# New engine orders, and identity products in TensorE's gaps of the attention stage

## The chip, the cores and the metric

The kernel runs on the 8 cores of one Trainium2 chip, four to a die. Every core works on its own 512 tokens and no core talks to another. The time is that of the device for one execution, in microseconds, of the slowest core. In a core, TensorE (PE) does matrix products, VectorE (DVE), ScalarE (ACT) and GpSimd (POOL) do elementwise work, and SyncE (SP) starts most transfers. Each engine works through its own queue in order; semaphores tie them together.

## The reference

One transformer layer on 4096 tokens of width 256, in F32:

```python
x = x + attn(layernorm(x))     # W_qkv, W_out, b_out; 16 heads of 16
x = x + ffn(layernorm(x))

# attn: per token, the heads attend to each other
scores = einsum('bshd,bsHd->bshH', q, k) / sqrt(16)
attn = einsum('bshH,bsHd->bshd', softmax(scores), v) @ W_out + b_out

# ffn: a shared expert (352 wide) and 16 routed experts of width 176
w = sigmoid(xt @ gate_w.T), best 2 of 4 groups, best 4 experts, divided by their sum
y = sum_e w_e * ((silu(xt @ W1_e.T) * (xt @ W3_e.T)) @ W2_e.T)
z = (silu(xt @ Ws1.T) * (xt @ Ws3.T)) @ Ws2.T
out = y + z
```

The attention is over the 16 heads of one token. All experts are computed for all tokens, with the weight `comb` being zero for those not picked.

## The kernel before

A core has four tiles (t = 0 to 3) of 128 tokens. Every large product is done in three parts: each operand is split into a part of type fp32r (`w_hi`, "hi") and the rest (`w_lo`, "lo"), and `product` (line 803) adds hi by hi, hi by lo and lo by hi, with two halves of the contraction each, thus six instructions. Plain F32 operands (`dots`, `attended`, `att_transposed`) need two instructions for one product.

The weights come in 25 transfers on SP's queue and are treated in 43 pieces of at most 512 columns. Pieces 0 and 1 are those of queries and keys, 2 of values, 3 of the output projection, 4 of the router, 5 to 42 of the FFN's seven groups (six pieces each for the first five groups, then five, then three). ScalarE makes the hi part of each piece (`split_piece`, line 227). The lo part is made on VectorE for the pieces in `LO_ON_VECTOR` (line 465) and on POOL for the others (line 411). Each engine takes its pieces in order.

The attention of tile t, in order of its dependence: `statistics`, `moments`, `variance` (DVE), `inverse_deviation` (POOL), `normalised` (DVE), `n1_transposed` (PE), `n1_hi` (ACT), `n1_lo` (DVE), `queries_keys` and `values` (PE), `queries_keys_out` and `values_out` (ACT), `qk_transposed` and `v_transposed` (DVE), `dots` (PE, 64 small instructions), `v_grouped` (PE), `values_grouped` (ACT), `maximum`, `shift`, `score_transposed` (DVE), `softmax_exp` (ACT), `attended` (PE), `divided` (DVE), `att_transposed` (PE), `att_hi` (ACT), `att_lo` (DVE), `projection` (PE), `residual` (DVE). Then the second norm with `n2_transposed`, `n2_hi`, `n2_lo`, then `router` (PE), `router_exp` (ACT) and the fifteen steps of `routing` (DVE), which yield `comb[t]`.

The FFN of a tile is seven groups; tick k = 7 t + group. Of one tick: `up(k, 0)` into bank `h1`, `silu(k)` (ACT) into `g`, `up(k, 1)` into bank `h3`, `gated(k)` (DVE), `g_transposed(k)` (PE), `g_split(k)` (ACT), `g_rest(k)` (DVE), `down(k)` (PE) into bank `y`. `up(k, 0)` waits for `silu(k - 1)`, `up(k, 1)` for `gated(k - 1)`. In the first tile `up` and `down` wait for the lo parts of their pieces too. `gated(0)` needs `comb[0]`. `finish(t)` adds the result and SP sends it out.

The order of all this on each engine is written out by hand, call after call, at the end of each engine's block (ACT from line 294, POOL from 426, DVE from 652, PE from 945). In these lists the attention of later tiles is placed between the ticks of the FFN of earlier ones. ScalarE loads a function table when it changes between silu and exp; copies need no change.

Of the kernel before, what the change touches and what calls it, by code (L numbers as in the profile page):

```python
# [26 lines left out]
P = 128  # L27
# [69 lines left out]
LO_ON_VECTOR = {1, 3, 11, 13, 22, 35}  # L97


def build(nc, x, weights, b_out, out):  # L100
    with ExitStack() as ctx:
# [119 lines left out]
        def _(act):  # L221
# [83 lines left out]
            softmax_exp(0)  # L305
            split_piece(16)
            n1_hi(1)
            split_piece(17, 18, 19, 20)
            n1_hi(2)
            split_piece(21)  # L310
            queries_keys_out(1)
            split_piece(22)
            n1_hi(3)
            split_piece(23)
            values_out(1)
            split_piece(24)
            att_hi(0)
            split_piece(25, 26, 27, 28, 29, 30)
            values_grouped(1)
            split_piece(31, 32, 33)  # L320
            softmax_exp(1)
            split_piece(34)
# [12 lines left out]
            g_split(0)  # L335
            silu(1)
            g_split(1)
            silu(2)
            softmax_exp(2)
            queries_keys_out(3)  # L340
            g_split(2)
            silu(3)
            n2_hi(1)
            g_split(3)
            silu(4)
            router_exp(1)
            g_split(4)
            silu(5)
            silu(6)
            g_split(5)  # L350
            att_hi(2)
            silu(7)
            g_split(6)
            values_out(3)
# [4 lines left out]
            softmax_exp(3)  # L359
            n2_hi(2)  # L360
            g_split(9)
            silu(10)
            router_exp(2)
            g_split(10)
            silu(11)
            values_grouped(3)
            g_split(11)
            silu(12)
            silu(13)
            g_split(12)  # L370
            att_hi(3)
            silu(14)
            g_split(13)
            g_split(14)
            silu(15)
            g_split(15)
            silu(16)
            n2_hi(3)
            g_split(16)
            silu(17)  # L380
            router_exp(3)
# [23 lines left out]
        def _(pool):  # L405
# [53 lines left out]
        def _(dve):  # L459
# [212 lines left out]
            score_transposed(0)  # L672
            normalised(0, 1)
            variance(0, 2)
            statistics(0, 3)
            moments(0, 3)
            variance(0, 3)
            split_piece(11)
            n1_lo(1)
            normalised(0, 2)  # L680
            split_piece(13)
            normalised(0, 3)
            n1_lo(2)
# [7 lines left out]
            shift(1)  # L691
            statistics(1, 0)
            score_transposed(1)
            moments(1, 0)
            variance(1, 0)
            split_piece(22)
# [12 lines left out]
            statistics(1, 1)  # L709
            shift(2)  # L710
            moments(1, 1)
            score_transposed(2)
            variance(1, 1)
            g_rest(1)
# [85 lines left out]
        def _(pe):  # L800
            mm = nc.tensor.matmul
# [336 lines left out]
```

## Time and profile before

| | us |
|---|---|
| median of 3 runs | 199.29 (199.19 to 200.67) |
| profiled execution | 199.24 |
| its span, slowest core (5) | 197.5 |
| spans of the eight cores | 195.3 to 197.5 |
| PE busy | 163.8 (83%) |
| VectorE busy | 114.1 (58%) |
| ScalarE busy | 84.3 (43%) |
| POOL busy | 56.7 (29%) |

All times in the rows are microseconds from the start of the span of that core, unless marked ns. Core 5 is meant where none is named. An engine's timeline gives start, duration, engine, line, operation, output, inputs and count, and in brackets how long the engine had been idle and what released it. Several records of one kind are merged into one row; its duration runs from the first start to the last end, and so holds the latency of the last one.

### The profile page before, as it was taken

What the parts mean: (1) busy time and instruction counts of PE and PEld (TensorE: products, weight loads), DVE (VectorE), ACT (ScalarE), POOL (GpSimd) and SP (SyncE); (2) the same over time, 40 slices, a digit from 0 to 9 for tenths busy, and PEclk for the clock granted to TensorE, in tenths of its full rate; (3) what the DMA queues carried; (4) which work ended last, traced back from release to release, by engine and by line L of the source; (5) the groups of instructions that cost most, each with busy time, mean ns of one, the idle gap of its engine ahead of it and who ended that gap; (6) DMA issues with size and microseconds to landing.
All of it is one profiled execution on the core that took longest, in us unless ns stands there. A gap on an engine that the chain in (4) does not pass through costs nothing.

```text
span 197.5 us, 3316 instructions; the slowest of 8 cores (195.3 to 197.5 us)
## 1 busy us (share of the span) xinstructions
PE 163.8 (83%) x1264; PEld 140.9 (71%) x1264; DVE 114.1 (58%) x305; ACT 84.3 (43%) x149; POOL 56.7 (29%) x61
## 2 busy tenths in 40 slices
PE   0264294889929997999999899999997998999982
PEld 0153183768718786999878789988886996888881
DVE  6416986786996894565498274627456423333441
ACT  0628767776934265542225754212255111222210
POOL 6359699929990097000000000001000000000000
PEclk9996558557975999999999999999999999999999
DMA  5999999940000000000000000000000000000000
GB/s 104 188 344 307 278 295 332 328 160 3 0 3 0 0 0 0 3 0 3 2 27 3 0 0 0 3 0 27 3 0 2 2 3 0 27 0 0 3 0 27
DMA packets 4784, 12.22 MB, mean 62 GB/s; under 512 B 640, under 2 KB 1920, under 8 KB 4768
## 3 DMA queue, kind: packets, MB, share of 16 engines
q1 hardware_dynamic: 4720, 11.88, 19.7%
q0 software_dynamic: 48, 0.13, 0.9%
q8 instruction: 10, 0.16, 0.3%
q14 instruction: 6, 0.05, 0.1%
HBM read 11.49 MB, written 0.52 MB: 61 GB/s over the span
## 4 chain that ended last, share of the span: by engine, by line
PE 70%; DVE 9%; ACT 8%; DMA 5%; issue 4%; SPq 2%; ACTq 0%; DVEq 0%
PE h L807 31%; PE y L941 19%; PE gps L924 6%; DMA loaded<-weights 5%; PE scores L807 5%; ACT L285 3%; PE scores L855 3%; PE pa L807 3%; PE ops L876 2%; ACT g L285 2%; SPq L206 2%; DVE work L530 1%; DVE work L548 1%; PE pa L818 1%; ACT w_hi L227 1%
## 5 line engine op out<-in xcount | busy, mean ns | idle before, releaser
L807 PE MATMUL h<-w_hi,xt 128*128 128x512 f32 (+2 forms) x224 | 67.8, 388 | 4.2 <-ACT g L285 4.1
L411 POOL TENSOR_TENSOR w_lo<-loaded,w_hi 128x512 fp32r<-128x512 f32 (+3 forms) x37 | 46.1, 1273 | 6.0 <-ACT w_hi L227 6.0
L807 PEld LDWEIGHTS h<-w_hi,xt 128*128 128x128 f32 x224 | 37.8, 191 | 11.6 <-ACT g L285 5.4
L292 ACT ACTIVATE g_hi<-gps 128x512 fp32r<-128x512 f32 (+2 forms) x28 | 15.4, 551 | 64.9 <-PE gps L924 64.9
L645 DVE TENSOR_TENSOR g_lo<-gps,g_hi 128x512 fp32r<-128x512 f32 (+2 forms) x28 | 17.7, 632 | 32.1 <-ACT g_hi L292 32.1
L807 PE MATMUL h<-w_lo,xt 128*128 128x512 f32 (+2 forms) x112 | 32.6, 372 | 0.0
L637 DVE SCALAR_TENSOR_TENSOR g<-g,comb,h 128x176 f32<-128x176 f32 (+6 forms) x88 | 25.1, 342 | 12.8 <-ACT g L285 9.2
L941 PE MATMUL y<-w_hi,g_hi 128*128 128x256 f32 (+1 forms) x100 | 28.7, 287 | 1.5 <-DVE g_lo L645 1.4
L941 PE MATMUL y<-w_lo,g_hi 128*128 128x256 f32 (+1 forms) x100 | 28.1, 281 | 0.0
L941 PE MATMUL y<-w_hi,g_lo 128*128 128x256 f32 (+1 forms) x100 | 28.1, 281 | 0.0
L227 ACT ACTIVATE w_hi<-loaded 128x512 fp32r<-128x512 f32 (+3 forms) x43 | 24.2, 606 | 6.1 <-DMA loaded<-weights 5.9
L417 POOL TENSOR_TENSOR rstd<-var,neg_half 128x1 f32<-128x1 f32 x8 | 4.8, 604 | 72.4 <-DVE var L500 72.4
L285 ACT ACTIVATE g<-h 128x512 f32<-128x512 f32 (+2 forms) x28 | 15.3, 546 | 20.7 <-PE gps L924 20.6
L807 PEld LDWEIGHTS h<-w_lo,xt 128*128 128x128 f32 x112 | 20.6, 191 | 3.5
L941 PEld LDWEIGHTS y<-w_hi,g_hi 128*128 128x128 f32 (+1 forms) x100 | 18.8, 188 | 3.4 <-DVE g_lo L645 2.5
L941 PEld LDWEIGHTS y<-w_lo,g_hi 128*128 128x128 f32 (+1 forms) x100 | 18.8, 188 | 0.7
L941 PEld LDWEIGHTS y<-w_hi,g_lo 128*128 128x128 f32 (+1 forms) x100 | 18.9, 189 | 0.0
L924 PE MATMUL gps<-ident,g 128*128 128x128 f32 (+1 forms) x100 | 15.9, 278 | 0.0
L807 PE MATMUL scores<-w_hi,nt 128*128 128x512 f32 (+1 forms) x32 | 11.5, 467 | 3.7 <-DVE nt L512 2.8
L924 PEld LDWEIGHTS gps<-ident,g 128*128 128x128 f32 (+1 forms) x100 | 12.1, 142 | 0.5
L807 PEld LDWEIGHTS scores<-w_hi,nt 128*128 128x128 f32 x32 | 7.8, 267 | 5.8 <-DVE w_lo L465 3.2
L855 PE MATMUL scores<-work 32*64 32x64 f32 x256 | 7.3, 269 | 5.3 <-DVE work L530 4.9
(93 smaller groups left out, 184.4 us busy)
## 6 DMA issues: line engine op xcount, KB each, us to landing
loaded<-weights SPq DMA_DIRECT2D x18, 512.0 KB, 17.3
loaded<-weights SPq DMA_DIRECT2D x4, 256.0 KB, 6.1
out<-xs SPq DMA_DIRECT2D x4, 128.0 KB, 1.7
xs<-x SPq DMA_DIRECT2D x1, 384.0 KB, 9.1
loaded<-weights SPq DMA_DIRECT2D x1, 192.0 KB, 15.7
xs<-x SPq DMA_DIRECT2D x1, 128.0 KB, 2.9
bias<-b_out POOLq DMA_DIRECT2D x1, 128.0 KB, 6.8
loaded<-weights SPq DMA_DIRECT2D x1, 128.0 KB, 19.9
```

Source lines behind the costliest of these rows:

```text
L206: sp.dma_start(loaded[k][:], weights[:, LOAD_AT[k]:LOAD_AT[k + 1]]).then_inc(load_in[k], 16)
L227: copy(w_hi[:, piece_cols(k)], unsplit(k), ACT.Copy).then_inc(piece_hi, 1)
L285: copy(g[:, :n], h1[:, :n], ACT.Silu).then_inc(silu_done, 1)
L292: copy(g_hi[:r, :n], gps[:r, :n], ACT.Copy).then_inc(ghi_done, 1)
L411: tt(w_lo[:, piece_cols(k)], unsplit(k), w_hi[:, piece_cols(k)].bitcast(F32), ALU.subtract).then_inc(piece_lo_p, 1)
L417: tt(rstd[:, i:i + 1], var[:, i:i + 1], neg_half[:], ALU.pow).then_inc(n_rstd[norm], 1)
L637: last = vec.scalar_tensor_tensor(g[:, c0:c1], g[:, c0:c1], comb[t][:, e:e + 1], h3[:, c0:c1], ALU.mult, ALU.mult)
L645: vec.tensor_tensor(g_lo[:r, :n], gps[:r, :n], g_hi[:r, :n].bitcast(F32), ALU.subtract).then_inc(glo_done, 1)
L807: last = mm(to, left(lp, k), right(rp, k), start=(n == 0 and k == 0), stop=(n == 2 and k == KD - 1))
L855: last = mm(scores[64 * u:64 * u + 64, at:at + ROWS64], qkvt[quarter, 0, four, :], qkvt[quarter, 1, four, :], start=True, stop=True)
L924: last = nc.tensor.transpose(gps[:r, j * P:(j + 1) * P], g[:, j * r:(j + 1) * r], ident[:])
L941: last = mm(y[:, :D], gp[:r, rows], wp[:r, w], start=(grp == 0 and j == 0 and m == 0), stop=(grp == GROUPS - 1 and j == c - 1 and m == 2), ...
```

## The change

Four things change and nothing else.

1. `LO_ON_VECTOR` shrinks from six pieces to three (0, 2, 8), so POOL makes 40 lo parts rather than 37.
2. The order lists of ScalarE, POOL, VectorE and PE are new, in the attention of all tiles and in the FFN's ticks up to about 20.
3. PE gets a function `filler(count)`: `count` plain F32 products of the identity (128 by 128) with itself, repeated to 512 columns, written to bank `h1`, which nothing reads before `up(0, 0)` overwrites it.
4. 17 such products stand in PE's list: 4 ahead of `n1_transposed(0)`, 2 behind it, 1 behind `values(0)`, 5 behind `v_grouped(0)`, 1 behind `n1_transposed(1)`, 1 behind `values(1)`, 1 behind `att_transposed(0)`, 2 behind `v_grouped(1)`. None waits for anything but PE's own queue.

The diff, cut to the parts that the text speaks of:

```diff
-LO_ON_VECTOR = {1, 3, 11, 13, 22, 35}
+LO_ON_VECTOR = {0, 2, 8}
...
+            def filler(count):
+
+                for _ in range(count):
+                    mm(h1[:], ident[:], ident[:, None, :].broadcast_to([P, 4, P]), start=True, stop=True)
+
...
```

PE, up to the first products of tick 1:

```diff
             pe.wait_ge(consts, 3)
 
+            filler(4)
             n1_transposed(0)
+            filler(2)
             queries_keys(0)
             values(0)
+            filler(1)
             dots(0)
             v_grouped(0)
+            filler(5)
+            attended(0)
             n1_transposed(1)
-            attended(0)
+            filler(1)
+            n1_transposed(2)
             queries_keys(1)
-            n1_transposed(2)
+            n1_transposed(3)
             values(1)
-            n1_transposed(3)
+            filler(1)
             att_transposed(0)
+            filler(1)
             dots(1)
             projection(0)
             v_grouped(1)
+            filler(2)
             queries_keys(2)
             values(2)
             n2_transposed(0)
             attended(1)
+            router(0)
             up(0, 0)
-            router(0)
             up(0, 1)
+            dots(2)
             up(1, 0)
             att_transposed(1)
-            dots(2)
-            v_grouped(2)
-            projection(1)
             g_transposed(0)
             up(1, 1)
+            projection(1)
...
```

ScalarE, up to the second silu:

```diff
-            split_piece(0, 1)
+            split_piece(0)
             n1_hi(0)
-            split_piece(2, 3, 4, 5)
+            split_piece(1, 2)
             queries_keys_out(0)
-            split_piece(6)
             values_out(0)
-            split_piece(7, 8, 9, 10, 11)
+            split_piece(3, 4, 5, 6)
             values_grouped(0)
-            split_piece(12, 13, 14, 15)
+            split_piece(7, 8, 9, 10)
             softmax_exp(0)
+            split_piece(11, 12, 13)
+            n1_hi(1)
...
             n2_hi(0)
-            split_piece(35)
             queries_keys_out(2)
-            split_piece(36)
             values_out(2)
-            split_piece(37)
+            split_piece(30)
+            router_exp(0)
+            split_piece(31, 32)
             silu(0)
-            router_exp(0)
-            split_piece(38, 39)
+            split_piece(33, 34, 35, 36)
             att_hi(1)
-            split_piece(40, 41, 42)
-            values_grouped(2)
             g_split(0)
             silu(1)
+            split_piece(37, 38, 39, 40, 41, 42)
             g_split(1)
             silu(2)
             softmax_exp(2)
+            n2_hi(1)
+            g_split(2)
+            router_exp(1)
+            silu(3)
...
```

POOL:

```diff
             inverse_deviation(0, 0)
-            split_piece(0, 2)
+            split_piece(1)
             add_bias(0)
-            split_piece(4, 5, 6, 7, 8)
+            split_piece(3, 4, 5, 6)
             inverse_deviation(0, 1)
-            split_piece(9, 10)
+            split_piece(7)
             inverse_deviation(0, 2)
             add_bias(1)
-            split_piece(12)
             inverse_deviation(0, 3)
             add_bias(2)
-            split_piece(14)
             add_bias(3)
-            split_piece(15, 16, 17, 18, 19, 20, 21)
+            split_piece(9, 10, 11, 12, 13, 14, 15)
             inverse_deviation(1, 0)
-            split_piece(23, 24, 25, 26, 27, 28, 29, 30, 31, 32, 33, 34)
+            split_piece(16, 17, 18, 19, 20, 21, 22, 23, 24, 25, 26)
             inverse_deviation(1, 1)
-            split_piece(36, 37, 38, 39, 40, 41, 42)
+            split_piece(27, 28, 29, 30, 31, 32, 33, 34, 35, 36, 37, 38, 39, 40, 41, 42)
```

VectorE, around the first tiles:

```diff
             normalised(0, 0)
-            split_piece(1)
+            split_piece(0)
             n1_lo(0)
-            split_piece(3)
+            split_piece(2)
             qk_transposed(0)
+            v_transposed(0)
             statistics(0, 1)
-            v_transposed(0)
             moments(0, 1)
+            maximum(0)
+            shift(0)
+            variance(0, 1)
             statistics(0, 2)
-            maximum(0)
-            variance(0, 1)
-            shift(0)
+            score_transposed(0)
             moments(0, 2)
...
             normalised(1, 0)
             n2_lo(0)
+            qk_transposed(2)
+            routing(0, *range(15))
             divided(1)
-            qk_transposed(2)
-            v_transposed(2)
-            routing(0, *range(15))
-            att_lo(1)
             gated(0)
             maximum(2)
-            residual(1)
+            att_lo(1)
             g_rest(0)
             gated(1)
+            residual(1)
             statistics(1, 1)
...
```

## Rows read from the trace of the kernel before

**Rows 1.** Cores: span and mean granted TensorE clock, slowest core.

```profile
core 5: 197.5 us, clock 0.913
```

**Rows 2.** Page, slices: granted TensorE clock in tenths, 40 slices, core 5.

```profile
PEclk9996558557975999999999999999999999999999
```

**Rows 3.** Stretches: length, busy PE, PEld, DVE, ACT, POOL; clock, DMA, GB/s.

```profile
16.50:30.00 13.50, 8.79 (x111) 6.96 (x111) 11.46 (x21) 9.63 (x18) 11.96 (x12) 0.51 0.99 293
...
35.80:39.70 3.90, 3.78 (x71) 3.48 (x72) 2.51 (x3) 2.96 (x6) 3.86 (x4) 0.50 1.01 321
...
57.10:64.00 6.90, 4.42 (x16) 3.96 (x16) 5.12 (x13) 1.87 (x2) 2.05 (x2) 0.51 0.00 0
64.00:193.00 129.00, 124.14 (x892) 109.08 (x890) 68.60 (x216) 45.74 (x79) 10.09 (x10) 1.00 0.01 4
```

**Rows 4.** PE's timeline, core 5.

```profile
5.81 0.66 PE L818 MATMUL pa<-ident,xn 128*128 128x128 f32 x2 [5.81 <-DVE xn L507]
9.29 1.19 PE L807 MATMUL scores<-w_hi,nt 128*128 128x512 f32 x2 [2.82 <-DVE nt L512]
...
17.50 2.35 PE L855 MATMUL scores<-work 32*64 32x64 f32 x64 [4.31 <-DVE work L530]
...
25.13 1.98 PE L876 MATMUL ops<-work,vg 128*64 128x64 f32 x32
27.04 1.22 PE L807 MATMUL scores<-w_hi,nt 128*128 128x512 f32 x2
...
35.83 2.35 PE L855 MATMUL scores<-work 32*64 32x64 f32 x64 [0.60 <-DVE work L530]
...
45.54 0.69 PE L818 MATMUL pa<-ident,xm 128*128 128x128 f32 x2
...
47.55 0.73 PE L807 MATMUL h<-w_hi,xt 128*128 128x512 f32 x2
...
52.63 0.68 PE L887 MATMUL pa<-perm,att 128*128 128x128 f32 x4
53.24 1.48 PE L855 MATMUL scores<-work 32*64 32x64 f32 x64
...
59.58 0.80 PE L807 MATMUL pa<-w_hi,at 128*128 128x256 f32 x2 [4.27 <-DVE at L516]
...
61.02 1.05 PE L924 MATMUL gps<-ident,g 128*128 128x128 f32 x4
```

**Rows 5.** ScalarE's timeline, core 5, around the first copy of queries and keys.

```profile
14.36 0.63 ACT L227 ACTIVATE w_hi<-loaded 128x512 fp32r<-128x512 f32 x1 [0.94 <-DMA loaded<-weights]
14.90 0.58 ACT L241 ACTIVATE work<-scores 128x512 f32<-128x512 f32 x1
```

**Rows 6.** VectorE's timeline, core 5.

```profile
15.51 1.94 DVE L530 STREAM_TRANSPOSE work<-work 128x512 f32<-128x512 f32 x2 [1.48 <-ACT work L241]
...
19.92 1.22 DVE L543 TENSOR_REDUCE top<-scores 128x16 f32<-128x1024 f32 x1 [1.00 <-PE scores L855]
```

**Rows 7.** Table loads: those of the silu line, and ScalarE's timeline.

```profile
L285 ACT ACT_TABLE_LOAD  x7: 1283/1283/1283, 49.0 to 150.5; - x7
...
50.90 1.28 ACT L278 ACT_TABLE_LOAD   x1
52.19 0.18 ACT L278 ACTIVATE sig<-pa 128x16 f32<-128x16 f32 x1
```

**Rows 8.** Page, costliest groups (first row); waits of all engines (second row).

```profile
L807 PE MATMUL h<-w_hi,xt 128*128 128x512 f32 (+2 forms) x224 | 67.8, 388 | 4.2 <-ACT g L285 4.1
...
PE h L807 <- ACT g L285: 4.1, 5, 1.2
```

**Rows 9.** PE's timeline, core 0.

```profile
25.45 1.98 PE L876 MATMUL ops<-work,vg 128*64 128x64 f32 x32 [0.93 <-ACT work L264]
27.36 1.22 PE L807 MATMUL scores<-w_hi,nt 128*128 128x512 f32 x2
...
29.12 0.64 PE L807 MATMUL scores<-w_hi,nt 128*128 128x512 f32 x2
```

More of the change, by code:

```diff
@@ L690, in _ @@
             residual(0)
-            shift(1)
             statistics(1, 0)
-            score_transposed(1)
             moments(1, 0)
             variance(1, 0)
-            split_piece(22)
+            shift(1)
+            score_transposed(1)
             normalised(1, 0)
             n2_lo(0)
+            qk_transposed(2)
+            routing(0, *range(15))
             divided(1)
-            qk_transposed(2)
-            v_transposed(2)
-            routing(0, *range(15))
-            att_lo(1)
             gated(0)
             maximum(2)
-            residual(1)
+            att_lo(1)
             g_rest(0)
             gated(1)
+            residual(1)
             statistics(1, 1)
+            moments(1, 1)
+            variance(1, 1)
             shift(2)
-            moments(1, 1)
+            v_transposed(2)
             score_transposed(2)
-            variance(1, 1)
+            normalised(1, 1)
             g_rest(1)
-            split_piece(35)
             gated(2)
-            normalised(1, 1)
+            n2_lo(1)
+            g_rest(2)
+            routing(1, *range(15))
+            gated(3)
             qk_transposed(3)
-            g_rest(2)
-            gated(3)
-            n2_lo(1)
             g_rest(3)
             gated(4)
-            routing(1, *range(15))
+            divided(2)
             g_rest(4)
             gated(5)
-            divided(2)
+            att_lo(2)
             gated(6)
             g_rest(5)
-            att_lo(2)
-            gated(7)
-            g_rest(6)
             residual(2)
@@ L736, in _ @@
             variance(1, 2)
+            normalised(1, 2)
+            gated(7)
+            g_rest(6)
+            n2_lo(2)
             v_transposed(3)
@@ L740, in _ @@
             gated(8)
-            normalised(1, 2)
+            g_rest(8)
+            gated(9)
+            routing(2, *range(15))
+            g_rest(9)
+            gated(10)
             maximum(3)
@@ L744, in _ @@
             score_transposed(3)
-            g_rest(8)
-            gated(9)
-            n2_lo(2)
-            g_rest(9)
-            gated(10)
-            routing(2, *range(15))
             g_rest(10)
@@ L755, in _ @@
             divided(3)
+            g_rest(12)
             gated(13)
-            g_rest(12)
-            att_lo(3)
             gated(14)
             g_rest(13)
+            att_lo(3)
+            finish(1)
             residual(3)
             statistics(1, 3)
-            finish(1)
+            g_rest(14)
             moments(1, 3)
             variance(1, 3)
-            g_rest(14)
+            gated(15)
             normalised(1, 3)
-            gated(15)
             g_rest(15)
+            n2_lo(3)
             gated(16)
-            n2_lo(3)
+            routing(3, *range(15))
             g_rest(16)
             gated(17)
-            routing(3, *range(15))
             g_rest(17)
@@ L979, in _ @@
             up(2, 1)
-            queries_keys(3)
             up(3, 0)
+            n2_transposed(1)
             down(1)
             g_transposed(2)
+            router(1)
             up(3, 1)
-            n2_transposed(1)
+            down(2)
             up(4, 0)
-            down(2)
+            v_grouped(2)
+            queries_keys(3)
+            attended(2)
             g_transposed(3)
             up(4, 1)
-            router(1)
+            up(5, 0)
             down(3)
-            up(5, 0)
             g_transposed(4)
             up(5, 1)
-            attended(2)
+            att_transposed(2)
             down(4)
@@ L999, in _ @@
             up(6, 1)
-            att_transposed(2)
+            projection(2)
             up(7, 0)
@@ L1004, in _ @@
             g_transposed(6)
-            projection(2)
+            n2_transposed(2)
+            values(3)
             up(8, 0)
-            values(3)
             down(6)
@@ L1010, in _ @@
             up(8, 1)
-            dots(3)
             up(9, 0)
@@ L1015, in _ @@
             up(9, 1)
-            n2_transposed(2)
+            router(2)
             up(10, 0)
@@ L1020, in _ @@
             up(10, 1)
-            router(2)
+            dots(3)
             up(11, 0)
@@ L1025, in _ @@
             up(11, 1)
-            v_grouped(3)
+            up(12, 0)
             down(10)
-            up(12, 0)
             g_transposed(11)
             up(12, 1)
-            attended(3)
+            v_grouped(3)
             down(11)
             up(13, 0)
+            attended(3)
             g_transposed(12)
             up(13, 1)
-            att_transposed(3)
             up(14, 0)
@@ L1040, in _ @@
             g_transposed(13)
-            projection(3)
+            att_transposed(3)
             up(15, 0)
             down(13)
+            projection(3)
             g_transposed(14)
@@ L1048, in _ @@
             g_transposed(15)
+            n2_transposed(3)
             up(16, 1)
-            n2_transposed(3)
             up(17, 0)
+            router(3)
             down(15)
```

52 lines of the change are left out of this document (21 added, 31 removed).

## Prediction, made before the changed kernel was run

> **What bounds the kernel now.** I read the spans of the cores first. Core 5 is the slowest [rows 1], and its profiled execution took 199.24 us for a span of 197.5 us, so 1.7 us lie around the span. The sum below is made against this 199.24, which stands within 0.1 us of the median of 199.29.
>
> The page's slices come next [rows 2]. The granted clock of TensorE (PE) sinks to about half twice in the first quarter and is full after it. The table of stretches gives the sizes [rows 3]. From 64 to 193 us PE is busy 124.1 of 129 us at full clock, which is 2.4 GHz. From 16.5 to 30 us the clock is 0.5, which is 1.2 GHz. It is so again at 35.8 to 39.7, and from 57.1 to 64. So the FFN part is bound by PE's own work, and everything ahead of it is a latency chain. What can be won is how early PE reaches the dense part, plus the hole at 55 to 64 us.
>
> PE's timeline shows the chain on core 5 [rows 4]: `n1_transposed(0)` at 5.81, `queries_keys(0)` at 9.29, `dots(0)` at 17.50, `attended(0)` at 25.13, `queries_keys(1)` at 27.04, `dots(1)` at 35.83, `n2_transposed(0)` at 45.54, `up(0, 0)` at 47.55, then `projection(1)` at 59.58 after a wait of 4.27 us, and `g_transposed(0)` at 61.02. The table of waits names what still stops PE later: `up` waiting for ScalarE's silu, 4.1 us in total [rows 8].
>
> **The price of the low clock.** Dots cost 2.35 us at 35.83 and 1.48 at 53.24 [rows 4]. Two fp32r products of 512 columns took 0.64 us at the high rate [rows 9] and one alone has a mean of 0.39 [rows 8], so they start 0.23 to 0.25 apart. Six make 1.4 us, which is `queries_keys` high; low it is 2.6. `queries_keys(0)` was low too, though the record shows no level before 16.5 us. Its two `w_hi` products took 1.19 us against 0.73 for the same shape in `up` [rows 4].
>
> **The fillers.** One is a plain F32 product of 512 columns, and the trace has none. The nearest row is `att_transposed`: F32, 128 columns, two instructions each, four instructions in 0.68 us; with about 0.3 for one alone their spacing is 0.11 to 0.14 [rows 4]. Four times the columns gives 0.44 per instruction at the shorter of these, 0.88 per filler high, 1.75 low. The lower bound is the spacing of an fp32r product of 512 columns, 0.23: 0.46 per filler high, 0.9 low. I take the upper value, since operand type and weights are those of this row. (The Trainium skill, "Perfetto Trace Analysis", Engine Utilization, halves the array's output rate for FP32_LOW_HIGH; as an estimate from that page an F32 instruction of 512 columns takes 0.43 us, 0.85 per filler; with it the sum stays, and without it the lower bound would ease the first two gaps by 1 to 2 us.)
>
> Do they raise the clock? On core 0 PE ran `attended(0)`, which is F32 too, at the low rate from 25.45, then fp32r products, and within that unbroken run the pair at 29.12 took 0.64 us where the pair at 27.36 took 1.22 [rows 9]. So F32 products did not hinder the rise. Against it: on core 5 PE was busy 3.78 of the 3.9 us from 35.8, over half of it 32-row dots, and stayed at 0.50 [rows 3]. The fillers are 128 by 128, so I put them with core 0. A full clock then comes some 3 to 6 us after the first filler.
>
> There are 17 fillers, all ahead of `up(0, 0)`. The order is strict on PE's queue, so a filler that is longer than its gap delays all that follows.
>
> **Step 1, to `queries_keys(0)`: a small loss.** The identity is there at 1.5 us. Four fillers, two or three low and the rest high, end at 6.7 to 7.7, so `n1_transposed(0)` is 1 to 2 us later than 5.81. ScalarE now does `n1_hi(0)` before it splits piece 1, and that piece's lower half goes to POOL: 0.4 + 0.55 + 1.26 us after the transpose. `queries_keys(0)` starts at 9.5 to 10.5, middle 10.0, against 9.29. The two fillers of this gap (1.75 high) are hidden under that chain; at the low clock they are 3.5 and push it out by another 1.
>
> **Step 2, to `dots(0)`: gain 3.5.** In before, `queries_keys_out(0)` stood behind a split that waited for its load until 14.36, though its product was done at 12 [rows 5]. It now stands ahead of pieces 3 to 6. From 10.0: product 1.4, copy 0.58, two transposes on VectorE (DVE) 1.94 [rows 6], so `dots(0)` at 14.0 against 17.50.
>
> **Step 3, to `queries_keys(1)`: gain 3.8.** Dots 1.4, then `maximum`, `shift`, `score_transposed` at 1.22, 1.22, 1.25, small ones 0.4, exp 1.04 (the first of these is in [rows 6]): `attended(0)` at 20.5 against 25.13. The five fillers (4.4) run from 15.8 to 20.2, just inside. Then 1.1 for `attended`, 0.35 for the transpose, 0.38 and 0.42 for `n1_hi` and `n1_lo`: 23.2 against 27.04.
>
> **Step 4, to `dots(1)`: 28.9 against 35.83.** Product 1.4, `divided(0)` 1.7 and `n1_lo(3)` 0.41, `qk_transposed(1)` 1.92, and about 0.3 of hand-overs. The fillers here are single ones in gaps that DVE ends.
>
> **Step 5, to `n2_transposed(0)`: 36.0 against 45.54.** Dots 1.4, `maximum` 1.22, `residual` 0.42, `statistics` 0.42, small ones 0.3, `shift` 1.22, `score_transposed` 1.23, `normalised(1, 0)` 0.9 (0.41 alone, 1.37 in the row, with POOL at work). `queries_keys(2)` and `values(2)`, which end before it, cost 2.1 where they cost 4.2. `split_piece(22)` (0.68) is gone from DVE's chain. POOL now has pieces 9 to 15 ahead of `inverse_deviation(1, 0)`: 7 at 1.26 from 24.6 end at 33.4, a microsecond before it is wanted.
>
> **Step 6, to `up(0, 0)`.** 0.35, then `attended(1)` 1.1, then `router(0)` 0.6, which has moved ahead: 38.1 against 47.55.
>
> **Step 7, to `g_transposed(0)`.** DVE sets it: after `n2_lo(0)` at 37.2 comes `qk_transposed(2)` 1.95, then the fifteen steps of `routing(0)`, 6.7 us in before, from the end of the router's exp at 52.4 [rows 7] to `att_lo(1)` at 59.1, the releaser of `projection(1)` at 59.58 [rows 4], then `divided(1)` 1.65 and `gated(0)` 0.9: 48.4 against 61.02. PE idles about 3.6 us here, waiting for `att`, so the hole of 4.27 is shifted and hardly shorter. The clock may fall again.
>
> Gain to here 12.6. Of PE's work `v_grouped(2)` 0.45 and `projection(1)` 0.7 are still to do, minus 1.15. The 3.4 us that `g_transposed(0)` and `up(1, 1)` took low, 61.02 to 64.4, are 1.85 high; I count half of the 1.6, plus 0.8.
>
> **Step 8, later.** Router and softmax exps are grouped: before has seven table loads ahead of silus, of 1.28 us each [rows 7], and six ahead of exps; the new order has five and four. PE's five waits for silu follow such loads; with a third of them gone 1 to 1.4 us come back, I take 1.0. (The Trainium skill, "ScalarE: Activation LUTs", What ACT_TABLE_LOAD costs, adds a drain of 1.38 us to each; the rows disagree, as exp starts 0.01 us after its load ends [rows 7]. By the page the four loads would free 10.6 us of ScalarE, by the rows 5.1, and PE's share would double to 2.) POOL gets three pieces more, 3.8 us. It finishes its last one near 73, by 27 to 42 at 1.26 after `inverse_deviation(1, 1)` at 53; `up(5, 0)` wants piece 36 at 68.5 and it is there at 65.7. That cover gone, each microsecond of POOL is one of PE.
>
> **Sum.** 197.5 - 12.6 + 1.15 - 0.8 - 1.0 = 184.2; with 1.7 around it 186.0 us. This is 6.7% less than 199.24.
>
> **Rivals.**
> (a) Forecast, 62%: clock high through most of the stage, 183 to 190.
> (b) Clock high only in parts, 18%: in the stretch of dots and transposes at 14 to 16 us it falls back, as it stayed low under dots at 35.83. Then two of the five fillers are low (+1.8), the first six cost 2 more, and dots, projection and `queries_keys(2)` of the second round cost 2.5 more: about 192.
> (c) Data or supply bound, 8%: POOL's pieces or DVE's routing come later and half of step 7 and all of step 8 are lost: about 195.
> (d) The other side, 8%: products of the identity with itself don't raise the clock. Place: PE's queue. Six fillers at 1.75 put `queries_keys(0)` at 12.3; five more (8.8) put `attended(0)` at 30 against 25.13, `queries_keys(1)` at 34.3, and two more `up(0, 0)` at 57.5, 10 us late. The reorder returns about 3.5: 206. It decides once the five take over 7 us, that is, if four of the five run low.
> (e) The two cancel, 4%: 197 to 201. The reorder gives 5 and half the fillers' low cost takes it.
>
> So faster by over 1% holds (a), (b), (c), which is 88%; I keep 86%, within 1% 5%, slower 9% (1% is about what a measurement of this kernel can tell from no change). The range that holds 8 in 10 takes (a) and (b): 182 to 193.
>
> **What would show it.** Right: the granted clock at full by 8 us and through most slices to 47; `h<-ident` pairs at 0.88 us; `dots(0)` near 14, `attended(0)` near 20.5, `n2_transposed(0)` near 36, `g_transposed(0)` near 48.4; five table loads ahead of silus. Wrong: fillers near 1.7 us past 8 us, PE work waiting behind a filler with its inputs ready, `up` in the first tile waiting for `w_lo` from POOL, or a hole after `up(1, 0)` longer than 4 us.

## The result and the profile after

The median is 190.87 us (4 runs, 190.11 to 191.66) against 199.37 for the kernel before in the same session. The ratio is 0.957 (0.951 to 0.964), so 4.3% is gained where 6.7% was forecast. The profiled execution took 190.49 us. Ratios are formed without slow executions, in which a die or single cores ran longer than the rest; the two kernels below that hold POOL back had four such among twelve, at 202.26 and 916.98 us and at 205.38 and 205.53 us, and whether holding POOL has a part in them is open.

Cores of the kernel after (span and mean granted TensorE clock), answering to [rows 1]:

```profile
core 0: 188.7 us, clock 0.982
core 1: 184.4 us, clock 0.997
...
die 0 (median of its cores): 186.2 us, clock 0.987
die 1 (median of its cores): 186.3 us, clock 0.985
```

The page's slices, to be held against [rows 2], and its row of the fillers:

```profile
PEclk9996999999789999999999999999999999999999
...
L821 PE MATMUL h<-ident 128*128 128x512 f32 x34 | 19.0, 690 | 1.6 <-POOL ident L425 1.6
```

The low clock is gone from most of the attention stage. Two short falls are left on core 0, near 16 and near 50 us. The whole program now ends at 184.4 us on core 1, which had neither fall in the two stretches measured below, and at 188.7 on core 0, which had both. The first fall is on three cores (0, 4 and 5), the second on every core but core 1, with a granted clock of 0.51 to 0.66 from 49.3 to 52.5 us. The forecast of the span was 184.2.

PE's timeline of the kernel after, core 0, the rows that answer to [rows 4]:

```profile
1.57 5.43 PE L821 MATMUL h<-ident 128*128 128x512 f32 x8 [1.57 <-POOL ident L425]
...
9.60 0.70 PE L798 MATMUL scores<-w_hi,nt 128*128 128x512 f32 x2 [0.67 <-issue]
...
13.90 1.48 PE L851 MATMUL scores<-work 32*64 32x64 f32 x64 [1.09 <-DVE work L524]
...
16.21 5.72 PE L821 MATMUL h<-ident 128*128 128x512 f32 x10
21.86 1.15 PE L872 MATMUL ops<-work,vg 128*64 128x64 f32 x32
...
24.57 0.71 PE L798 MATMUL scores<-w_hi,nt 128*128 128x512 f32 x2
...
30.79 1.48 PE L851 MATMUL scores<-work 32*64 32x64 f32 x64 [0.28 <-DVE work L524]
...
38.24 0.38 PE L809 MATMUL pa<-ident,xm 128*128 128x128 f32 x2
...
40.32 0.71 PE L798 MATMUL h<-w_hi,xt 128*128 128x512 f32 x2
...
49.41 1.22 PE L883 MATMUL pa<-perm,att 128*128 128x128 f32 x4 [3.08 <-DVE att L561]
50.42 1.06 PE L920 MATMUL gps<-ident,g 128*128 128x128 f32 x4
...
72.73 0.66 PE L920 MATMUL gps<-ident,g 128*128 128x128 f32 x4 [1.61 <-DVE g L631]
```

And two of the same rows on core 1:

```profile
16.07 4.46 PE L821 MATMUL h<-ident 128*128 128x512 f32 x10
20.88 1.15 PE L872 MATMUL ops<-work,vg 128*64 128x64 f32 x32 [0.35 <-ACT work L264]
```

Both rounds of dots now cost 1.48 us. Five fillers take 4.46 us on core 1 and 5.72 on core 0, where `attended(0)` starts a microsecond later for it. The last row of core 0 is a wait that the forecast did not have: `g_transposed` of a later tick waits for `gated`, which waits for the routing of tile 1. On the other seven cores this wait is 0.4 us.

Stretches of the kernel after (busy time of PE, PEld, DVE, ACT, POOL with counts, granted clock, DMA share, GB/s), core 0:

```profile
15.50:19.50 4.00, 4.00 (x9) 2.10 (x9) 3.96 (x6) 3.00 (x7) 2.85 (x4) 0.60 1.01 324
...
49.40:52.60 3.20, 3.19 (x12) 2.90 (x13) 2.60 (x5) 1.47 (x4) 0.00 (x0) 0.51 0.00 0
50.42:188.70 138.28, 129.55 (x917) 113.06 (x916) 75.81 (x222) 48.02 (x86) 20.81 (x19) 0.99 0.02 5
```

Core 1:

```profile
15.50:19.50 4.00, 4.00 (x24) 2.03 (x15) 3.75 (x5) 3.77 (x8) 3.95 (x6) 1.00 0.99 314
...
49.40:52.60 3.20, 3.20 (x19) 2.72 (x18) 3.02 (x10) 3.20 (x8) 0.00 (x0) 1.00 0.00 0
...
48.49:184.40 135.91, 128.43 (x916) 112.12 (x916) 74.75 (x222) 47.98 (x86) 21.17 (x20) 1.00 0.02 5
```

Core 0's clock was 0.60 in the first spell, though PE was busy all through it, and 0.51 behind the wait of 3.08 us for `att`. In the latter spell it did 12 matrix instructions where core 1 did 19. The last row of either core is all that follows its `g_transposed(0)`. The same stretch of the kernel before, core 5, from its own `g_transposed(0)` on:

```profile
61.02:197.50 136.48, 128.09 (x907) 112.36 (x906) 70.83 (x221) 47.99 (x80) 10.09 (x10) 0.99 0.01 5
```

What ends PE's idle time, core 0 of the kernel after (total, times, longest):

```profile
PE h L798 <- ACT g L285: 2.3, 3, 1.2
PE y L937 <- DVE g_lo L639: 1.9, 4, 0.9
PE gps L920 <- DVE g L631: 1.6, 1, 1.6
```

`up` waiting for silu fell from 4.1 us [rows 8] to 2.3, but the last row has come up.

### The profile page after: what moved, and what is told of

It is laid out like the page before. It is cut to its first block, busy times and chain, and to the rows that moved or that the text cites. A ratio compares the mean times of both kernels' runs of the same rounds, so it can differ in the third digit from the quotient of the medians.

```text
span 188.7 us, 3379 instructions; the slowest of 8 cores (184.4 to 188.7 us)
## 1 busy us (share of the span) xinstructions
PE 171.2 (91%) x1298; PEld 139.2 (74%) x1298; DVE 113.3 (60%) x302; ACT 79.3 (42%) x145; POOL 59.4 (31%) x64
## 4 chain that ended last, share of the span: by engine, by line
PE 72%; DVE 17%; issue 5%; ACT 4%; POOL 0%; DVEq 0%; POOLq 0%; ACTq 0%
PE h L798 30%; PE y L937 18%; PE h L821 7%; PE gps L920 6%; PE scores L798 3%; DVE work L524 3%; PE scores L851 2%; DVE g_lo L639 2%; DVE gsel L596 1%; PE pa L798 1%; DVE epick L598 1%; DVE g L631 1%; ACT g_hi L292 1%; PE ops L872 1%; PE pa L809 1%
## 5 line engine op out<-in xcount | busy, mean ns | idle before, releaser
L798 PE MATMUL h<-w_hi,xt 128*128 128x512 f32 (+2 forms) x224 | 66.4, 386 | 2.3 <-ACT g L285 2.3
L407 POOL TENSOR_TENSOR w_lo<-loaded,w_hi 128x512 fp32r<-128x512 f32 (+3 forms) x40 | 48.3, 1246 | 5.3 <-ACT w_hi L227 5.3
L292 ACT ACTIVATE g_hi<-gps 128x512 fp32r<-128x512 f32 (+2 forms) x28 | 15.5, 552 | 60.2 <-PE gps L920 60.2
L937 PE MATMUL y<-w_hi,g_hi 128*128 128x256 f32 (+1 forms) x100 | 28.9, 289 | 2.0 <-DVE g_lo L639 1.9
L227 ACT ACTIVATE w_hi<-loaded 128x512 fp32r<-128x512 f32 (+3 forms) x43 | 23.4, 605 | 0.2
L821 PE MATMUL h<-ident 128*128 128x512 f32 x34 | 19.0, 690 | 1.6 <-POOL ident L425 1.6
L821 PEld LDWEIGHTS h<-ident 128*128 128x128 f32 x34 | 7.0, 228 | 7.8 <-issue 6.2
L798 PE MATMUL scores<-w_hi,nt 128*128 128x512 f32 (+1 forms) x32 | 8.3, 353 | 1.4 <-DVE work L542 0.7
```

Source lines behind the costliest of these rows:

```text
L227: copy(w_hi[:, piece_cols(k)], unsplit(k), ACT.Copy).then_inc(piece_hi, 1)
L292: copy(g_hi[:r, :n], gps[:r, :n], ACT.Copy).then_inc(ghi_done, 1)
L407: tt(w_lo[:, piece_cols(k)], unsplit(k), w_hi[:, piece_cols(k)].bitcast(F32), ALU.subtract).then_inc(piece_lo_p, 1)
L798: last = mm(to, left(lp, k), right(rp, k), start=(n == 0 and k == 0), stop=(n == 2 and k == KD - 1))
L821: mm(h1[:], ident[:], ident[:, None, :].broadcast_to([P, 4, P]), start=True, stop=True)
L937: last = mm(y[:, :D], gp[:r, rows], wp[:r, w], start=(grp == 0 and j == 0 and m == 0), stop=(grp == GROUPS - 1 and j == c - 1 and m == 2), ...
```

## The experiments

The theory: the gain consists of shorter chains by the new order and a clock that the fillers hold up, and what was missed lies in two falls of the clock and in `routing(0)` on VectorE, stretched while POOL works. The rivals: either part alone gives all; POOL's work is harmless; only products raise the clock, and another operation wouldn't. Not taken apart are the new orders and the new choice of pieces whose lo part VectorE makes: both are "the order" below. All ratios are against the kernel before, run beside; experiments e1 and e3 to e10 start from the kernel after, e2, e11 and e12 from the kernel before.

### The orders without any filler

```diff
-            filler(4)
...
-            filler(2)
```

(all eight calls, 17 products; the choice of `LO_ON_VECTOR` stays the new one)

> The changed kernel with its 17 identity products taken out, so the new orders alone. Theory (orders and fillers each give a part: the fillers keep the clock high, and the new orders start the chain earlier): dots(0) near 14.3 us but 2.35 long, attended(0) near 22 and 1.98 long, queries_keys(1) near 25.4 at the low clock, n2_transposed(0) near 42, up(0, 0) near 45.8 instead of 40.3; about 195.5 us. Rival A (the orders do it all and the fillers only fill): within 1 us of the changed kernel's 190.9. Rival B (the fillers do it all): near 199.

Measured: 195.92 us, ratio 0.979 (0.974 to 0.984). PE's timeline of this kernel, core 4, the slowest:

```profile
14.40 2.35 PE L851 MATMUL scores<-work 32*64 32x64 f32 x64 [1.37 <-DVE work L524]
...
21.98 1.98 PE L872 MATMUL ops<-work,vg 128*64 128x64 f32 x32 [4.18 <-ACT work L264]
```

The dots are low again at nearly the same start, 14.40 against 13.90, and `attended(0)` starts at 21.98, near core 0's 21.86 of the kernel after. So the order moved the first round by itself. The clock gains in the rounds behind it: `up(0, 0)` is at 45.97 here and at 40.32 with fillers. The fillers are worth 4 to 5 us in the new order (5.0 by the medians, 4.3 by the ratios, each against its own runs of the kernel before).

### The fillers alone in the old order

```diff
+            filler(4)
             n1_transposed(0)
+            filler(2)
             queries_keys(0)
             values(0)
+            filler(1)
             dots(0)
             v_grouped(0)
+            filler(5)
...
```

(and the five other calls at the matching places)

> The kernel before with the same 17 identity products at the matching places, orders and piece split as before. Theory: dots(0) stays near 17.5, since the copy of queries and keys still stands behind the piece that lands at 14.4, but dots, projection, queries_keys(1), (2) and attended run at the high clock; up(0, 0) near 41.5 instead of 47.55, the hole of 4.3 us before projection(1) stays; about 193.5 us. Rival A (orders do it all): 199. Rival B (the fillers do it all): 191. The sum of the savings of this and of the orders alone should come near 8.5 us if the two parts add; if each needs the other, both stay above 196.

Measured: 199.64 us (10 runs), ratio 0.997 (0.994 to 1.000). The expectation fell. PE's timeline of this kernel, core 5:

```profile
16.51 2.35 PE L860 MATMUL scores<-work 32*64 32x64 f32 x64 [3.03 <-DVE work L530]
...
19.70 6.17 PE L830 MATMUL h<-ident 128*128 128x512 f32 x10
...
26.02 1.15 PE L881 MATMUL ops<-work,vg 128*64 128x64 f32 x32
```

And core 1:

```profile
16.62 1.47 PE L860 MATMUL scores<-work 32*64 32x64 f32 x64 [3.14 <-DVE work L530]
...
18.52 6.15 PE L830 MATMUL h<-ident 128*128 128x512 f32 x10
```

In the old order a wait of 3.03 us stands ahead of `dots(0)` on core 5, and the dots behind it are low. The five fillers then cost 6.17 us. On core 1 the dots were high even behind a wait of 3.14, and the clock fell only during the fillers; on the other seven cores dots took 1.91 to 2.35 us, low for all or a part of their length. The exp that `attended(0)` needs ended at 24.21 (its record starts at 23.17 and takes 1.04), and `attended(0)` ran at 26.02, so the fillers themselves delay it by 1.5 us or so. A single filler follows on the chain, behind `attended(0)`. Core 5 still ended 1.3 us earlier than in the kernel before (196.2 for 197.5); the slowest core of this execution was core 3, at 199.8, whose copy of queries and keys ran at 16.42, behind a piece that waited for its load. With ratios of 0.979 and 0.997 for the parts and 0.957 for both, 1.9%, some 3.7 us, exist only in the combination.

### The old order, with the fillers fitted

Two attempts at what kept the fillers from paying there. The first moves ScalarE's copy of tile 0 ahead of two pieces, which shortens the gap ahead of `dots(0)`; the second leaves the order alone and puts four fillers into that gap, in all 4, 2, 4, 5 and 2.

```diff
-            split_piece(2, 3, 4, 5)
+            split_piece(2, 3, 4)
             queries_keys_out(0)
-            split_piece(6)
             values_out(0)
-            split_piece(7, 8, 9, 10, 11)
+            split_piece(5, 6, 7, 8, 9, 10, 11)
```

> The fillers in the old orders, as in the run of the fillers alone, with one further edit: on ScalarE the copies of queries, keys and values of tile 0 stand ahead of piece 5 and 6 rather than behind piece 5. Theory (the fillers gave nothing alone because the late copy leaves TensorE 3 to 4 us without work ahead of dots(0), the clock falls, and the five fillers then last 6.2 us and end after their gap): dots(0) near 15 instead of 16.5 to 19, most cores keep the clock or regain it, attended(0) near 22 to 23 instead of 26; near 196 against 199.6. Rival (the fillers' cost lies in the later gaps or in the routing hole): 198.5 or more, only the shift of dots(0) itself partly kept.

Measured: 199.76 us, ratio 0.999 (0.995 to 1.003). The expectation fell again. ScalarE's timeline, core 6, the slowest:

```profile
24.04 0.63 ACT L227 ACTIVATE w_hi<-loaded 128x512 fp32r<-128x512 f32 x1 [2.35 <-DMA loaded<-weights]
```

The dots are high on this core (1.48 us at 15.15), but its exp starts at 24.57, behind this split, which waited 2.35 us for its load, and `attended(0)` still starts at 25.66. The old order has exp behind piece 15, the new one behind piece 10, so in the old one a load can hold the chain whatever the clock is. On cores 1, 3 and 7 `attended(0)` did come at 22.7 to 23.6, near the 22 to 23 of the theory.

```diff
             values(0)
+            filler(4)
             dots(0)
             v_grouped(0)
+            filler(5)
...
             n1_transposed(3)
+            filler(2)
             att_transposed(0)
```

> The kernel before, orders as before, with 17 identity products again, but fitted to its own gaps: 4 ahead of n1_transposed(0), 2 behind it, 4 (not 1) behind values(0), 5 behind v_grouped(0), 2 (not 1) behind n1_transposed(3), none behind attended(0), att_transposed(0) or v_grouped(1), where the next work had its inputs ready. Theory (the fillers gave nothing in the old orders for want of fit: the clock fell in the 3 to 4 us ahead of dots(0), the five then ran low and ended 1.8 us after exp was ready, and single ones delayed ready work): dots(0) and the five run at the high clock, attended(0) near 24.2 instead of 26.0, queries_keys(1) near 25.3 instead of 27.7; near 196. Rival (in the old orders the chain through VectorE and ScalarE and the late loads set the pace whatever the clock): 198.5 or more.

Measured: 198.09 us, ratio 0.992 (0.988 to 0.995), between the expectations. PE's timeline, core 4, the slowest:

```profile
16.46 1.48 PE L860 MATMUL scores<-work 32*64 32x64 f32 x64 [0.52 <-DVE work L530]
...
18.36 4.46 PE L830 MATMUL h<-ident 128*128 128x512 f32 x10
...
23.64 1.15 PE L881 MATMUL ops<-work,vg 128*64 128x64 f32 x32 [0.58 <-ACT work L264]
...
33.92 2.27 PE L860 MATMUL scores<-work 32*64 32x64 f32 x64 [1.12 <-DVE work L530]
...
57.60 0.79 PE L807 MATMUL pa<-w_hi,at 128*128 128x256 f32 x2 [4.27 <-DVE at L516]
```

With the gap filled the dots are high on all eight cores, and the five fillers took 4.46 us on six of them and 6.15 on cores 0 and 6. On core 4 `attended(0)` is 1.5 us earlier than in [rows 4]. In the second round most of the dots are low again on this core, and the hole has its old length of 4.27 us; it stands 2.0 us earlier than in [rows 4], and the span is 2.1 us shorter (195.4 for 197.5). So the early start is kept, and next to nothing is added to it, where the theory wanted 3.7 us in all. That more fillers in the gap mend the first round is shown by the trace; in time, this run (0.988 to 0.995) and the unfitted fillers (0.994 to 1.000) just touch. Why the later rounds of the old order give no more was not taken apart.

### Only the first six fillers

The calls `filler(4)` and `filler(2)` stay, the other eleven products go.

> The changed kernel with only the first six identity products (4 and 2), the eleven later ones taken out. Theory (the clock must be held up in each gap anew): the clock is high for queries_keys(0) and values(0), 1.2 us gained there but 0.5 lost to the later start, then it falls in the 2 us before dots(0) and in the 4 us before attended(0), as with the orders alone; 195 to 195.5, hardly better than the 195.9 of the orders alone. Rival (the first rise is what matters, later gaps are short enough): near 191.

Measured: 195.13 us, ratio 0.978 (0.974 to 0.982), the same as with none. The slices of this kernel:

```profile
PEclk9997558559969999999999999999999999999999
```

The first six do raise the clock: the first `w_hi` pair of `queries_keys(0)` took 0.70 us on core 6, the slowest, at 10.39, where [rows 4] have 1.19. From 19 to 30 us it was 0.50 again. No gain from the first six alone is told apart from none; what the fillers are worth comes with the eleven in later gaps. Whether those eleven would do without the first six was not tried.

### Transposes in the place of products

```diff
-                for _ in range(count):
-                    mm(h1[:], ident[:], ident[:, None, :].broadcast_to([P, 4, P]), start=True, stop=True)
+                for n in range(8 * count):
+                    at = n % 4 * P
+                    nc.tensor.transpose(h1[:, at:at + P], ident[:], ident[:])
```

> The changed kernel with each filler product replaced by eight transposes of the identity, 0.11 us apart at the high clock, so again about 0.88 us per filler; at the low clock they stand 0.26 apart, 2.1 per filler. Theory (what counts is the kind of work: stretches of dots and transposes let the clock fall in the changed kernel): transposes don't bring the clock up, so the first four last 8.3 us and queries_keys(0) starts near 14.5 instead of 9.6, the five last over 8 us and the kernel lands at or above the kernel before, 200 to 208. Rival (any unbroken work on TensorE keeps the clock up): as the changed kernel, near 191.

Measured: 190.25 us, ratio 0.953 (0.948 to 0.958), the same as the products. The expectation fell. PE's timeline and stretches, core 0:

```profile
8.20 1.91 PE L822 MATMUL h<-ident 128*128 128x128 f32 x16
```

```profile
17.00:21.40 4.40, 4.40 (x42) 4.25 (x39) 4.30 (x10) 3.75 (x7) 3.22 (x4) 1.00 0.96 298
```

The 16 transposes behind `n1_transposed(0)` took 1.91 us, 0.12 each, where 0.11 was expected at the high clock and 0.26 at the low one, so the 32 ahead of them had raised it. Through 40 transposes the granted clock stayed at 1.00 on core 0; they took 4.53 us on six cores and 6.13 to 6.20 on two, as the five products took 4.46 on five cores and 5.72 to 6.15 on three. (The Trainium skill, "TensorE: Matmul & The Clock Gate", Part 4: PE-mode transpose, says that the full clock doesn't engage for transposes. By that rule this kernel would have been no better than the orders alone, 195.9; 190.25 was measured, so here the measurement decides against it, for F32 transposes of the identity.)

### The two falls, one filler call each

```diff
             up(1, 0)
+            filler(3, y)
             att_transposed(1)
```

(into bank `y`, which nothing reads before `down(0)` overwrites it)

> The changed kernel with 3 more identity products, into bank y, just ahead of att_transposed(1), where TensorE waits 1.9 to 3.1 us for att and several cores fall to the low clock after it. Theory: the fall at about 48 to 53 us is gone, g_transposed(0) and up(1, 1) take 1.85 instead of up to 3.3 us on the cores that fell; the products (2.6 us) end about 0.7 us after att is ready on the cores with the short wait, so the slowest core gains 0.5 to 1 us: about 190.1. Rival (the low clock there costs nothing, as VectorE sets the pace of this stretch): 191 to 191.8, the 0.7 us lost.

Measured: 189.11 us, ratio 0.946 (0.942 to 0.950), 1.8 us better than the kernel after. The stretch behind the wait, core 0, to be held against 0.51 and 12 instructions; the granted clock was full behind it on all eight cores:

```profile
49.40:52.60 3.20, 3.20 (x19) 2.76 (x18) 2.94 (x9) 3.15 (x8) 0.00 (x0) 1.00 0.00 0
```

```diff
             values(0)
-            filler(1)
+            filler(2)
             dots(0)
```

> The changed kernel with two identity products instead of one behind values(0), where TensorE then idles 1.1 us before dots(0). Theory: on three of eight cores the clock falls at 15.5 to 19.5 us, after this idle time and the small dots, and their five fillers take 5.7 to 6.2 us instead of 4.5, so attended(0) is up to 1.4 us late there; with the gap filled the fall is gone and the slowest core gains about 1 us: near 189.9. Rival (the fall comes from the dots and transposes themselves): no change, 190.9, and the five fillers still take about 6 us on some cores.

Measured: 189.81 us, ratio 0.948 (0.944 to 0.951), 1.1 us better. The five fillers took 4.46 us on all eight cores, where three cores had 5.72 to 6.15. Both together:

> The changed kernel with a second product behind values(0) and three more ahead of att_transposed(1), the two single edits together. Theory (they mend two separate falls of the clock): no core shows a granted clock below full between 9 us and the end of the stage, and the slowest core loses both delays: near 188.3, against 189.1 and 189.8 of the single ones. Rival (what one mends the other waits for anyway): 189.1.

Measured: 188.57 us, ratio 0.944 (0.940 to 0.948), with the mean clock of every core at 0.995 or more in all six executions. The two falls together cost about 2.3 us, and what is left above the forecast isn't the clock. That the two mendings add up isn't shown: the interval overlaps with that of the three fillers alone (0.942 to 0.950).

### POOL held back during `routing(0)`

```diff
-            split_piece(16, 17, 18, 19, 20, 21, 22, 23, 24, 25, 26)
+            split_piece(16, 17, 18, 19)
+            pool.wait_ge(comb_done, 1)
+            split_piece(20, 21, 22, 23, 24, 25, 26)
```

> The changed kernel, but POOL waits for comb(0) after its piece 19 and makes pieces 20 to 26 then; it had 7 us of idle time behind piece 26. Theory (steps of routing(0) are stretched because POOL works at the same time: gsel 1.33, epick 1.2, comb 0.8, wsel 0.6 us where 0.15 to 0.2 would do): routing(0) shortens from 6.4 to about 3.6 us, att_transposed(1) waits under 0.5 us instead of 1.9 to 3.1, the clock doesn't fall there, and the kernel gains 2.5 to 3 us: about 188. Rival A (the steps are slow by themselves): unchanged 190.9. Rival B (POOL's pieces become the bound in the first tile): up(3, 0) or up(4, 0) waits for w_lo, and the gain is given back: 190 to 192.

Measured: 186.01 us, ratio 0.932 (0.928 to 0.935). That is 4.9 us better than the kernel after, where the theory had expected 2.5 to 3. The trace read below is that of one more run of the same kernel:

> The kernel of the held-back POOL once more, for its trace alone. Theory: gsel, epick, wsel and comb of routing(0) take 0.2 us or less each, routing(0) about 3.6 us in all, att_transposed(1) waits under 0.5 us, and no up product waits for w_lo. Rival (POOL's pieces come late and something else gave the gain): the steps as long as before and a wait for w_lo in up(2, 1) or later.

VectorE's timeline of the kernel after, core 0, four of the fifteen steps of `routing(0)`, and the first of them on core 1:

```profile
42.85 1.33 DVE L596 TENSOR_SCALAR gsel<-left 128x4 f32<-128x4 f32 x1
44.21 1.21 DVE L598 TENSOR_TENSOR epick<-sig,gsel 128x16 f32<-128x16 f32 x1
...
46.08 0.58 DVE L610 SCALAR_TENSOR_TENSOR wsel<-left,sig 128x16 f32<-128x16 f32 x1
...
47.10 0.78 DVE L617 TENSOR_TENSOR comb<-wsel,wden 128x16 f32<-128x16 f32 x1
```

```profile
42.41 0.17 DVE L596 TENSOR_SCALAR gsel<-left 128x4 f32<-128x4 f32 x1
```

The same four with POOL held back, core 0:

```profile
43.59 0.17 DVE L598 TENSOR_SCALAR gsel<-left 128x4 f32<-128x4 f32 x1
43.80 0.18 DVE L600 TENSOR_TENSOR epick<-sig,gsel 128x16 f32<-128x16 f32 x1
...
44.63 0.17 DVE L612 SCALAR_TENSOR_TENSOR wsel<-left,sig 128x16 f32<-128x16 f32 x1
...
45.24 0.17 DVE L619 TENSOR_TENSOR comb<-wsel,wden 128x16 f32<-128x16 f32 x1
```

Four steps of at most 16 elements a partition took 3.90 us with POOL at work and 0.69 without, and nothing was changed between the two but POOL's order. In the kernel after, `gsel` took 1.33 us on cores 0 and 7 and 0.17 on the six others, and these two are the cores on which PE waited 3.08 us for `att`, where the others waited 1.86 to 1.90; the other three steps were long on all eight. POOL's own timeline shows that holding it was free, first in the kernel after, then in the held one, and PE's in the held one that the hole is closed, all on core 0:

```profile
56.06 0.55 POOL L413 TENSOR_TENSOR rstd<-var,neg_half 128x1 f32<-128x1 f32 x1 [6.99 <-DVE var L494]
```

```profile
45.50 8.98 POOL L407 TENSOR_TENSOR w_lo<-loaded,w_hi 128x512 fp32r<-128x512 f32 x7 [4.29 <-DVE comb L619]
```

```profile
47.13 0.71 PE L885 MATMUL pa<-perm,att 128*128 128x128 f32 x4
```

POOL idled 4.29 us ahead of 45.50, but in the kernel after it had idled 6.99 us ahead of `inverse_deviation(1, 1)`, so it only idles earlier. `att_transposed(1)` waits for nothing, and the clock doesn't fall behind it on any core: one edit removed the stretch, the wait and the fall. On core 0 the way from `up(0, 0)` to the end is 143.4 us for 148.4. Of these 5.0 us, 3.4 lie ahead of `g_transposed(0)` (6.7 for 10.1), 1.05 are PE's busy time behind it (128.50 for 129.55) and 0.6 its idle time there. The expectation had named the fall but priced little more than the shorter routing. On core 1, where `gsel` was short and the clock hadn't fallen, the same way is 142.2 us for 144.5, 2.3 less: the edit gives most on the cores that were slowest.

The hold with the second filler after `values(0)`:

> The changed kernel with both POOL held back until comb(0) and a second product behind values(0). Theory (independent mendings): the hold took 4.9 us off, the second product 1.1; the hold already removes the wait after which the clock fell at 48 us, so what is left for the product is the fall at 15.5 to 19.5 us: near 185.2. Rival (the slowest core is no longer set by that fall): 186.0 as with the hold alone.

Measured: 186.31 us, ratio 0.929 (0.924 to 0.934), not told apart from the hold alone. The lowest median is thus that of the kernel after with POOL held back, alone or with the second filler: 186.0 us, 2.5% under it. Holding POOL in the routing of tile 1 too, where a wait of 1.6 us stands on single cores, was not tried.

## Why the prediction was right, and where it was off

The time lies in the wide range, 182 to 193, and 0.9 us above (a)'s own end, 190: the forecast case in kind, with a part of (b). The mechanism was right and the size too large, 190.49 for 186.0 in the profiled execution. On core 0 the miss of 4.5 us splits so: 2.0 up to `g_transposed(0)`, at 50.42 for 48.4, and 2.5 behind it, 138.3 for 135.8. More than half of it is a spread over the cores: the cores of either die have a median of 186.2 or 186.3 for 184.2.

Core 1 came out at 184.4, but part of that is luck: its `up(0, 0)` was 1.8 us late (39.89 for 38.1), and step 7 took 8.6 us there for the 10.3 forecast, since `gsel` was short, so the two misses cancel at `g_transposed(0)`, 48.49 for 48.4. Behind it core 1 bears the forecast out: PE's busy time grew by 0.34 us against the kernel before (0.35 forecast) and its idle time shrank by 0.9 (1.0 forecast).

**Steps 1 and 2** held: `queries_keys(0)` at 9.60 for 10.0, `dots(0)` at 13.90 for 14.0.

**Step 3** is the first term that was mis-sized. The price of a filler at the high clock was right, 4.46 us for five, 0.89 each, for 0.88. But the five took 5.72 us on core 0 as the clock stood at 0.60 for the stretch, so `attended(0)` was 1.4 us late and `queries_keys(1)` at 24.57 for 23.2. This is rival (b)'s place, "two of the five fillers are low (+1.8)", and somewhat less than its size: 1.3 us, 5.72 less 4.46, on core 0 and 1.7 on cores 4 and 5. It came on three of eight cores, and without the rest of (b). I had taken the fall as all or nothing over the kernel; it is a matter of each core.

**Steps 4 to 6**: the same lateness, and 0.5 us more on the way to `dots(1)`, at 30.79 for 28.9; `n2_transposed(0)` at 38.24 for 36.0, `up(0, 0)` at 40.32 for 38.1. The distances from `dots(1)` on are within 0.4 us of the forecast.

**Step 7** had the right view, a hole of 3.6 us (3.08 on core 0), and the right worry, that the clock may fall again. Its price for the routing was read from the old trace without the cause: `routing(0)` was put in at 6.7 us and measured 6.4, yet half of that is a stretch by POOL (the held kernel needs 3.1). Mis-sized is the term for the low clock behind the gap. "I count half of the 1.6" was too hopeful: core 0 did 12 instructions in 3.2 us at 0.51 there, seven of eight cores fell, and from `g_transposed(0)` on PE's busy time is 129.55 us against 128.09 in the kernel before. It was to grow by 0.35 (1.15 for the work still to do, less 0.8), and grew by 1.46: 1.1 us of the miss.

**Step 8** failed in its net on core 0, the core that sets the time. The stretch from `g_transposed(0)` holds 8.73 us of PE idle time (138.28 less 129.55), against 136.48 less 128.09, 8.39, in before. The loads did become five ahead of silus, and the waits for silu lost 1.8 us for the 1.0 forecast. They were given back: 1.6 us in a new wait for `gated` behind the routing of tile 1, and 0.5 in waits for `g_lo`. So the idle time grew by 0.3 where it was to shrink by 1.0: 1.3 us of the miss. On the other cores the wait for `gated` is 0.4 us, and step 8 held on core 1 (7.48 us idle for 8.39). The cover of POOL's pieces held, as no `up` waited for a lo part on any core.

**Rival (d)**, that the products don't raise the clock, is out. (e), that gain and cost cancel, is out for the new order; with the fillers alone the time of the kernel before was measured (0.997), though there the reorder that (e) counts on was missing. (c) put later routing and pieces at half of step 7 and all of step 8; its mechanism is the 1.3 us of step 8, its size wasn't reached.

## What to carry over

Work put into an engine's gaps to keep its clock must fit each gap, and it is safer if it fits at the low rate too: where the five fillers ran low they outlasted their gap and delayed ready work. It also needs an order that doesn't wait for something else: of the 4.3% the order alone gave about half (2.1%), the fillers alone almost nothing (0.3%), and the rest came only with both. Where a chain on VectorE sets the end, look at its smallest operations: if steps of 16 elements take a microsecond, ask what another engine does at that time. Here POOL was the cause, and moving its work by a few microseconds gave 4.9 us, twice what mending both falls of the clock gave.

## What the runs showed of the hardware

Small VectorE operations took 0.17 us with POOL idle and up to 1.33 with POOL at its 128x512 subtractions of 1.25 us each. The three steps with two tensors as inputs (`epick`, `wsel`, `comb`) were stretched on all eight cores; `gsel`, with one, on two cores of the kernel after and on six of the kernel before. Others beside them, such as MAX8 at 0.17 to 0.18, were not stretched. Why was not tried.

F32 transposes of the identity raised and held the granted clock like products. The wait ahead of small products doesn't settle their clock by itself: dots, 64 products of 32 by 64, ran low behind waits of 3.03 and 1.37 us, and even behind 0.60 in [rows 4], and high behind 0.52, 1.09 and 3.14. PE without a gap from 15.5 to 19.5 us was at 0.60 on core 0 and 1.00 on core 1 of the same execution. With one more filler ahead of the dots, the five behind them ran at the high clock on every core of the three traces that have it.
